# Masked-key sums by scans inside the expert block, and a context-matching layer as one pipeline over batches

**Profile.** How to read it: one execution, slowest core, us unless ns; L and a number is a source line. 1 busy time by engine, 2 the same in 40 slices (tenths; PEclk the granted TensorE clock), 3 DMA queues, 4 the chain that set the end, 5 groups by cost and what they waited for, 6 DMA issues and landing times. The chain is left out here.

```text
span 3019.7 us, 35730 instructions
## 1 busy us (share of the span) xinstructions
PE 2470.8 (82%) x11480; PEld 1571.6 (52%) x11480; DVE 1522.5 (50%) x4453; ACT 950.0 (31%) x2193; POOL 563.2 (19%) x700
## 2 busy tenths in 40 slices
PE   6799963569629999999669977685995799689999
PEld 3334432446415666666436654273583233368888
DVE  5277755542455555555431124334455678465555
ACT  3256632122234545445311112101123477300100
POOL 3022200034302222222112220002353221000000
PEclk9889986679859999999869987786997899889999
DMA  6532100411220000000022330002524522000001
GB/s 222 179 84 69 54 6 5 143 47 64 86 106 1 1 1 1 1 1 1 26 94 90 119 119 0 5 12 72 145 78 147 151 80 64 21 11 18 18 18 36
DMA packets 156495, 180.99 MB, mean 60 GB/s; under 512 B 19076, under 2 KB 133904, under 8 KB 155916
## 3 DMA queue, kind: packets, MB, share of 16 engines
q1 hardware_dynamic: 135368, 132.17, 14.0%
q0 software_dynamic: 14176, 40.08, 4.2%
q10 hardware_dynamic: 6768, 6.45, 0.6%
HBM read 133.50 MB, written 45.14 MB: 59 GB/s over the span
## 5 line engine op out<-in xcount | busy, mean ns | idle before, releaser
L2080 POOL TENSOR_SCALAR L1a_prob<-L1a_prob,L1a_rec 128x128 f32<-128x128 f32 (+3 forms) x128 | 143.5, 1121 | 493.3 <-DVE L1a_rec L2004 484.3
L543 DVE CUSTOM_DVE_ANT_0 L0at_junk<-L0at_sq,L_neg_q 128x512 bf16<-128x512 f32 x256 | 167.8, 688 | 79.9 <-PE L0at_sq L440 79.9
L1984 DVE CUSTOM_DVE_ANT_0 L1a_prob<-L1a_sq,L1x_am 128x128 f32<-128x128 f32 (+3 forms) x256 | 112.7, 486 | 153.3 <-PE L1a_sq L1864 153.3
L539 DVE TENSOR_REDUCE L3at_rowmax<-L3at_sq 128x1 f32<-128x512 f32 x256 | 161.2, 684 | 52.6 <-PE L3at_sq L440 51.8
L2486 PE MATMUL L3fm_pp<-L3f_w,norm 128*128 128x256 f32 x768 | 168.5, 380 | 0.0
L2486 PE MATMUL L3fm_pp<-L3f_w,L3fm_hT 128*128 128x256 f32 x768 | 168.3, 383 | 0.0
L2094 ACT ACTIVATE L1a_prob<-L1a_prob,L1a_neg 128x128 f32<-128x128 f32 (+3 forms) x256 | 140.2, 550 | 88.9 <-DVE L1a_en L1994 88.9
L590 ACT ACTIVATE L0at_prob<-L0at_sk 128x512 f32<-128x512 f32 x256 | 139.2, 598 | 65.2 <-PE L0at_sk L467 63.5
L2486 PEld LDWEIGHTS L3fm_pp<-L3f_w,L3fm_hT 128*128 128x128 f32 x768 | 147.5, 192 | 21.1 <-issue 0.6
L2486 PEld LDWEIGHTS L3fm_pp<-L3f_w,norm 128*128 128x128 f32 x768 | 145.4, 191 | 19.4
L590 ACT ACTIVATE L3at_prob<-L3at_sk 128x512 f32<-128x512 f32 x256 | 134.4, 602 | 43.3 <-PE L3at_sk L464 42.9
(11 more groups left out here) (559 smaller groups left out, 4922.1 us busy)
## 6 DMA issues: line engine op xcount, KB each, us to landing
L1f_wa<-in_L_w SPq DMA_DIRECT2D x8, 1024.0 KB, 9.4
L1f_wd<-in_L_w SPq DMA_DIRECT2D x8, 1024.0 KB, 6.0
L0at_qs<-q_parts SPq DMA_DIRECT2D x96, 64.0 KB, 2.4
L0at_ks<-k_parts SPq DMA_DIRECT2D x96, 64.0 KB, 2.4
token_rows<-norm SPq DMA_DIRECT2D x3, 2048.0 KB, 8.9
L3at_qs<-q_parts SPq DMA_DIRECT2D x96, 64.0 KB, 2.3
L3at_ks<-k_parts SPq DMA_DIRECT2D x96, 64.0 KB, 2.3
L3f_w<-in_L_W SPq DMA_DIRECT2D x24, 256.0 KB, 2.8
```

What stands on the lines that cost most here:

```text
L539: ins = nc.vector.tensor_reduce(dst, sq[k % NS][:, :], AX.X, ALU.max)
L543: ins = nc.vector.tensor_tensor_reduce(junk[:, k % 2, :], sq[k % NS][:, :], masks["neg_q"][:, (n // NG) * QT + t, :], 1.0, 3.0 * BIG, ALU. ...
L1984: nc.vector.tensor_tensor_reduce(prob[:, n % 2, h, tri_at(t)], sq[h][:, AT[t]:AT[t] + (t + 1) * P], am[:, n // NP, tri_at(t)], 1.0, 3.0 * BIG,
L2080: ins = nc.gpsimd.tensor_scalar(u, u, rec[:, 1, t:t + 1], None, ALU.mult)
```

**Old kernel.**

| what | value |
|---|---|
| median of 3 runs | 3021.33 us |
| profiled execution, its own time | 3021.46 us |
| profiled execution, span of the trace | 3019.7 us |
| TensorE matmul (PE) busy | 2470.8 us, 82% |
| VectorE (DVE) busy | 1522.5 us, 50% |
| ScalarE (ACT) busy | 950.0 us, 31% |
| GpSimd (POOL) busy | 563.2 us, 19% |
| mean granted TensorE clock | 0.89 |

**Task.**

```python
def L1_xattn(x, ctx):                        # 16 heads of 64
    s = where(causal, q @ k.T / sqrt(64), -1e5) + additive_mask
    return (softmax(s) @ v) @ W_O + b_O      # q, k, v = projections with biases
def L2_xattn(enc, dec):                      # enc = layernorm(x), dec = ctx
    Sim = (enc @ w1)[:, :, None] + (dec @ w2)[:, None, :] + (enc * w3) @ dec.T + b_sim
    hq = softmax(Sim, axis=2) @ dec
    Batt = softmax(max(Sim, axis=2), axis=1)             # over the 512 rows of a batch
    hc = Batt @ enc                                      # one row for a batch
    return concat(enc, hq, enc * hq, enc * hc) @ W_qv + b_qv
x = x + L0_xattn(layernorm(x), ctx); x = x + L0_experts(layernorm(x))
x = x + L1_xattn(layernorm(x), ctx); x = x + L1_experts(layernorm(x))
x = x + L2_xattn(layernorm(x), ctx); x = x + L2_experts(layernorm(x))   # router first
x = x + L3_xattn(layernorm(x), ctx); x = x + L3_mixture(layernorm(x))
```

**Modification.** The stage that builds the masks is gone. A class, Causal, does its work on VectorE and ScalarE between the tiles of the first layer's expert block. It keeps, for every position, the largest masked score and the sum of the masked exponentials, and the sum of the context columns weighted by them, each by a scan from the last key backwards. The attention multiplies its value weights with these column sums, where it multiplied the values with the masked exponentials. The attention's weights are loaded into the buffer of the experts' second weights as soon as the last tile has used them. Its value bias is added at the end, and its output bias on GpSimd. In the third layer the four stages and the router become one function, encode, whose engines go over the batches one after another, each batch at several steps at once; the part of the weights that multiplies enc * hc is scaled by hc and added to the part for enc. The product with w1 is taken on VectorE. Its weights are loaded beside the experts of the layer ahead.

```diff
+class Causal:
...
+    def load(self, queue):
+        queue.wait_ge(*self.free)
+        queue.dma_start(self.mb[:, :, :].rearrange("p b n -> p (b n)"), self.addm.partition_broadcast(P)
+                        ).then_inc(self.s_ld, 16)
+        queue.dma_start(self.tri[:, :], self.tri_d).then_inc(self.s_ld, 16)
...
+    def constants(self, nc, dve):
+        self.own = InOrder(dve, self.s_own)
...
+        self.own.after(nc.vector.memset(self.ucT[:, :, :, 0:1], 0.0))
+        dve.wait_ge(self.s_ld, 32)
+    def largest(self, nc, dve, b):
+        own, im = self.own, self.im
+        own.after(nc.vector.tensor_tensor(self.av[:, :], self.mb[:, b, ::-1], self.shift[:, :].to_broadcast([P, S]), ALU.add))
+        own.after(nc.vector.tensor_tensor_scan(im[:, 1:S + 1], self.av[:, :], self.av[:, :], BIG, ALU.max, ALU.max))
+        nc.vector.tensor_tensor(self.e[:, 0, :], im[:, 0:S], im[:, 1:S + 1], ALU.subtract)
+        nc.vector.tensor_tensor(self.e[:, 1, :], self.av[:, :], im[:, 1:S + 1], ALU.subtract).then_inc(self.s_low, 1)
+    def exps(self, nc, act, b):
+        act.wait_ge(self.s_low, b + 1)
+        nc.scalar.activation(self.e[:, :, :], self.e[:, :, :], ACT.Exp).then_inc(self.s_e, 1)
+    def weigh(self, nc, dve, b):
+        dve.wait_ge(self.s_e, b + 1)
+        nc.vector.tensor_tensor_scan(self.su[:, 1:S + 1], self.e[:, 0, :], self.e[:, 1, :], 0.0, ALU.mult, ALU.add)
+        for c in range(DC):
+            last = nc.vector.tensor_tensor(self.prod[:, c, :], self.cT[:, c, b * S:(b + 1) * S][:, ::-1], self.e[:, 1, :],
+                                           ALU.mult)
+        self.own.after(last)
+    def sums(self, nc, dve, b):
+        for c in range(DC):
+            last = nc.vector.tensor_tensor_scan(self.ucT[:, c, b, 1:S], self.e[:, 0, 0:S - 1], self.prod[:, c, 0:S - 1], 0.0,
+                                                ALU.mult, ALU.add)
+        self.own.after(last)
+    def columns(self, nc, dve, b):
+        r = slice(b * QT, (b + 1) * QT)
+        eye = self.ident[:, :].unsqueeze(1).to_broadcast([P, QT, P])
+        for k, row in enumerate((self.im, self.su)):
+            last = nc.vector.tensor_tensor(self.pick[:, k, :].rearrange("p (t j) -> p t j", t=QT),
+                                           row[:, 0:S][:, ::-1].rearrange("p (t j) -> p t j", t=QT), eye, ALU.mult)
+        self.own.after(last)
+        for k, col in enumerate((self.sufmax, self.usum)):
+            last = nc.vector.tensor_reduce(col[:, r], self.pick[:, k, :].rearrange("p (t j) -> p t j", t=QT), AX.X, ALU.add)
+        self.own.after(last)
+        for t in range(QT):
+            lo = tri_at(t).start
+            if t:
...
+            if later:
...
+                sp.dma_start(dst, src).then_inc(done, 16)
         @block.gpsimd
         def _(pool):
...
+                if causal is not None and s >= FIRST and s < FIRST + B * PERIOD:
+                    b, phase = (s - FIRST) // PERIOD, (s - FIRST) % PERIOD
+                    if phase == 0:
+                        causal.largest(nc, dve, b)
+                    if phase == 4:
+                        causal.weigh(nc, dve, b)
+                    if phase == 6:
+                        causal.sums(nc, dve, b)
+                    if phase == 8:
+                        causal.columns(nc, dve, b)
                 if s < N:
...
+def attend64(nc, name, xT, cT, weights, masks, x, oT, ident):
...
-                    for t in reversed(range(QT)):
-                        last = nc.tensor.matmul(bank[:, 0:(t + 1) * P], v[:, n % 2, t, :], uT[:, b, tri_at(t)],
-                                                start=(t == QT - 1), stop=(t == 0), skip_group_check=True)
+                    for c in range(DC):
+                        last = nc.tensor.matmul(bank[:, :], w[2][:, c, p * P:(p + 1) * P], ucT[:, c, b, :],
+                                                start=(c == 0), stop=(c == DC - 1))
...
+            dve.wait_ge(*loaded)
             nc.vector.tensor_scalar(bqk[:, 0, :], bqk[:, 0, :], scale, None, ALU.mult).then_inc(s_bq, 1)
-            for t in range(NT):
-                last = nc.vector.tensor_tensor(x[:, t, :], x[:, t, :], bo[:, :], ALU.add)
-            own.after(last)
...
         def _(pool):
+            pool.wait_ge(*loaded)
+            for t in range(NT):
+                nc.gpsimd.tensor_tensor(x[:, t, :], x[:, t, :], bo[:, :], ALU.add).then_inc(s_bo, 1)
...
+def encode(nc, name, xn, xnT, cT, crow, arrived, weights, x, xd, s_xd, logits, ident, ones):
...
+                sp.dma_start(rows(xd[g * S:(g + 1) * S, :]), xn[:, g * QT:(g + 1) * QT, :]).then_inc(s_xd, 16)
+        @block.gpsimd
+        def _(pool):
+            pool.wait_ge(*loaded)
+            for t in range(NT):
+                nc.gpsimd.tensor_tensor(x[:, t, :], x[:, t, :], bb[:, :], ALU.add).then_inc(s_b, 1)
...
+            def attend(b):
+                pe.wait_ge(s_at, turns(b))
...
+            def largest(b):
+                pe.wait_ge(s_mx, b + 1)
+                if b >= 3:
+                    pe.wait_ge(s_lg, b - 2)
+                nc.tensor.matmul(small[0:1, 0:P], mx[:, b:b + 1], ident[:, :], start=True, stop=True).then_inc(s_bt, 1)
+            def to_all(b):
+                pe.wait_ge(s_nm, b + 1)
+                nc.tensor.matmul(small[:, P:P + 1], ones[0:1, :], nm[0:1, b:b + 1], start=True, stop=True).then_inc(s_bb, 1)
+            def attended(b):
+                pe.wait_ge(s_batt, b + 1)
+                nc.tensor.matmul(small[:, P + 1:P + 2], ones[:, :], bs[:, b:b + 1], start=True, stop=True)
+                for c in range(DC):
+                    for t in range(QT):
+                        m = b * QT + t
+                        last = nc.tensor.matmul(small[:, P + 2 + c:P + 3 + c], xn[:, m, c * P:(c + 1) * P],
+                                                batt[:, m:m + 1], start=(t == 0), stop=(t == QT - 1))
+                last.then_inc(s_hc, 1)
...
+            def project(b):
+                pe.wait_ge(s_xh, DC * (b + 1))
+                pe.wait_ge(s_wc, b + 1)
...
+                    for c in range(DC):
+                        nc.tensor.matmul(out, hqT[:, b % 2, c, i], w[:, DC + c, :], start=(c == 0), stop=False)
+                    for c in range(DC):
+                        nc.tensor.matmul(out, xhT[:, b % 2, c, i], w[:, 2 * DC + c, :], start=False, stop=False)
+                    for c in range(DC):
+                        last = nc.tensor.matmul(out, xnT[:, c, n], wc[:, b % 2, c, :], start=False, stop=(c == DC - 1))
+                    last.then_inc(s_p, 1)
...
+            pe.wait_ge(*loaded)
+            pe.wait_ge(*arrived)
+            scores(0)
+            for b in range(B + 2):
+                if b + 1 < B:
+                    scores(b + 1)
+                if b < B:
+                    largest(b)
+                    turn(b)
+                    to_all(b)
+                    attend(b)
+                    attended(b)
+                if b >= 2:
+                    turn_norm(b - 2)
+                if 1 <= b <= B:
+                    project(b - 1)
+                if b >= 2:
+                    router(b - 2)
         @block.vector
...
+            def weigh(b):
+                dve.wait_ge(s_hc, b + 1)
+                own.after(nc.vector.reciprocal(rec[:, b:b + 1], small[:, P + 1:P + 2]))
+                own.after(nc.vector.tensor_scalar(hc[:, b, :], small[:, P + 2:P + 2 + DC], rec[:, b:b + 1], None, ALU.mult))
+                for c in range(DC):
+                    last = nc.vector.scalar_tensor_tensor(wc[:, b % 2, c, :], w[:, 3 * DC + c, :], hc[:, b, c:c + 1],
+                                                          w[:, c, :], ALU.mult, ALU.add)
+                last.then_inc(s_wc, 1)
...
+            for b in range(2):
+                enter(b)
+            own_part(0)
+            score_rows(0)
+            own_part(1)
+            for b in range(B + 2):
+                if b >= 3:
+                    keep_logits(b - 3)
+                if b + 1 < B:
+                    score_rows(b + 1)
+                if b < B:
+                    minus_largest(b)
+                if b >= 2:
+                    spread(b - 2)
+                if b < B:
+                    keep_largest(b)
+                if b + 2 < B:
+                    enter(b + 2)
+                    own_part(b + 2)
+                if b >= 2:
+                    normalize(b - 2)
+                if b < B:
+                    product(b)
+                    weigh(b)
+                if 1 <= b <= B:
+                    add(b - 1)
+            keep_logits(B - 1)
         @block.scalar
...
+            shared = st.sb("shared", [P, 8 * 4 * D])
+            w64 = [shared[:, k * 8 * D:(k + 1) * 8 * D].rearrange("p (c n) -> p c n", c=DC) for k in range(3)]
+            wo64 = shared[:, 3 * 8 * D:].rearrange("p (a d) -> p a d", d=D)
...
-            causal_masks(nc, "L1m", a, *masks, ident)
```

(243 more changed lines are left out.)

247 lines of the change are left out of this document (65 added, 182 removed).

**Effect.** Change in run time: -4.5%.

The changed kernel takes 2885.74 us (median; 2885.05 to 2886.51) where the kernel before took 3021.33 us. The ratio is 0.9553, with a 95% interval from 0.9541 to 0.9565: 135.6 us less. The profiled execution has a span of 2884.7 us, against 3019.7.

The account below looks back on a forecast made before the run. The prediction took TensorE to bound the kernel almost wherever the change acts. Its terms, 61 + 14 + 3 - 5 + 53 = 126 us less, gave 2895 us, with a range of 2865 to 2928.

Parts of the forecast that it names:

- The gap: Between first experts and second layer's attention, 838 to 902 us, TensorE works 11.60 of 64.00 us; removing this takes 61 us off.
- The 3 us kept for the hand-over: Time left over between the experts' block and the second layer's attention when the idle stretch there goes: 3 us.
- The scans in the experts: VectorE's scans in the experts' block come in bursts and wait for their loads: 5 us added.
- the shorter sum: Second layer's attention: the masked sum's four matmuls become two of 512, about 0.43 us in each of 32 pairs, 14 us less.
- the bias: Second layer's attention: moving the bias to GpSimd frees some 3 us at the start.
- The third layer: Third layer's attention, norm and router: 233 us become 180 by dropped work and pipelined batches, 53 us less.
- 10 + 12 + 18 = 40 us: Third layer, beside TensorE's 140 us of work: 10 us to start, 12 to drain, 18 for waits between engines.
- The way to end slower: Bursts stall TensorE in each experts' tile, 100 us more, and low-clock chains cost 90 us: some 3130 us; chance of slower 0.03.
- Its second half: Third layer's pipeline runs its chains one batch after another at the low clock of 0.61 to 0.62: 90 us more.

**Why the prediction was right in its sum and wrong in two of its terms.**

The main cause of the 135.6 us: two stretches in which TensorE stood waiting were shortened. Some 61 us are the stretch between the first experts and the second layer's attention, in which masks were built and weights loaded while TensorE worked for 11.60 of 64 us. Some 74 us are the third layer: about 45 because its batches now overlap, which takes away waits and the slower matmuls that went with them, and about 28 left for dropped work, early loads and borders of stages. With the third layer alone put back to its old stages the kernel took 2961.44 us, 75.7 above the changed kernel and 60.5 below the one before.

- **The gap (61 us taken off): right.** From the last up-matmul (the experts' first product) of the first experts to the first matmul of the attention 111.2 us became 49.9, 61.3 less. The weights are asked for at 811 to 829 us, behind the results' loads, and the attention starts at 843.2. The 3 us kept for the hand-over came out as 1.4 us from TensorE's last work on the results to the attention, and 1.7 us more for the collection ahead of it (46.8 to 48.5).
- **The scans in the experts (5 us added): right in size.** They cost 3.6 us, 2.2 of them at the start, where VectorE waited 3.45 us for the loads of the masks (from the first gather of rows to the first up-matmul it is 1.8 us more, 5.9 to 7.7). VectorE's 43 us more in that stretch (82.64 against 39.85) went into its idle time; TensorE stayed busy for 156 of 156 us.
- **The attention (14 us for the shorter sum, 3 for the bias): wrong.** It took 584.4 us before and 584.6 after, from its first matmul to its last addition. The step that failed is that TensorE's busy time of 532.88 in 538 us makes it the only limit. The saving itself came: by columns the 2.32 us give 0.46 us less rather than the 0.43 that the prediction took, and 0.44 was measured. But the loop had a second limit, longer by 0.05 us: GpSimd scales the second head's probabilities in 4.75 us, and 11.16 us of other engines' work lie between two scalings, 15.91 us in all, a pair's time before and after. The trace of the kernel before had a sign of it: over 30 pairs the weight loads of the transposes behind that scaling waited 18.5 us for GpSimd. What TensorE saved became a wait of 0.41 us for GpSimd. With the longest of GpSimd's four scalings left out the changed kernel took 2866.25 us, 19.5 less, at 15.42 us a pair; the kernel before, with the same left out, took 3020.83 us, no change beyond noise, at 15.86 us a pair. Of the bias's 3 us nothing shows: from the attention's first matmul to the first of a masked sum it is 7.9 us before and 8.3 after.
- **The third layer (53 us): right in kind, too small.** TensorE's remaining work was put at 140 us at the high clock and measured 138.1 at a mean granted clock of 0.92; at the high clock alone it would be less, so the match is partly luck. The mis-sized term is the waiting, put at 10 + 12 + 18 = 40 us; TensorE is idle for 21 us there, and the whole took 158.5 us where 180 were forecast. With the batches run one after another by the same matmuls the kernel took 2933.74 us, 48 more than the changed one, so that the overlap carries more than half of this part.
- **The sum:** 17 us too much in the attention and 21 too little in the third layer nearly cancel, so that 126 us forecast came close to the 135.6 measured partly by luck.
- **The way to end slower,** by bursts of scans that stall TensorE and chains run at the low clock, did not come about. Its second half is real in kind all the same, at about half of the 90 us that the prediction gave it: the third layer with its batches in turn ran at a mean granted clock of 0.84 in place of 0.92, and its 568 matmuls took 156.5 us in place of 138.1.

In the changed kernel the two longest waits left in that layer, 4.12 us each, show that price. Its timeline of the third layer, near the end, where the norm of the last batch but one is followed by the projection of the last, with the same four matmuls first after a wait and then in a full stream:

```profile
1897.36 1.97 PE L2285 MATMUL L2e_tp<-ident,norm 128*128 128x128 f32 x8 [4.12 <-DVE norm L2404]
1899.12 1.91 PE L2272 MATMUL L2e_ring<-L1y_wqv,L2e_hqT 128*128 128x256 f32 x4
...
1903.23 1.03 PE L2272 MATMUL L2e_ring<-L1y_wqv,L2e_hqT 128*128 128x256 f32 x4
```

After 4.12 us of waiting for the norm they take 1.91 us at a granted clock of 0.52 (1899.0 to 1902.3 us), and 1.03 us at 1.00 (1902.4 to 1911.0): the two levels of the clock, 1.2 and 2.4 GHz. The Trainium skill, in "TensorE: Matmul & The Clock Gate", section "HAM oscillation — how this bites in real kernels", describes the like in a loop that waits for its loads: the wait between two groups of matmuls throttles the array again, and the next group starts cold, at the low clock. The traces here agree: with the batches in turn, 25.6 us more idle time came with 18.4 us more time of the same matmuls.

**What to carry to other kernels.**

An engine that is busy all the time is not proof that its work is the only limit: look for the ring of dependencies that closes over the other engines, and for waits that are nearly due, such as weight loads that wait while the matmuls still run. If both are level, a cut must take from both: here 0.44 us taken from TensorE alone earned nothing, 1.56 us taken from GpSimd alone 0.05 us a pair, and both together 0.49. Where TensorE's clock falls around its waits, idle time costs more than itself, so filling the waits with another batch's work can earn more than the waits: here 25.6 us of idle time went together with 18.4 us of slower matmuls. Work that moves into another engine's idle time can be nearly free: 43 us of it cost 3.6 us here.

**What the runs showed of the hardware that was not expected.**

GpSimd scales a 128x512 float32 tile by a column in 1562 ns, VectorE the same form in 480 ns; the four tiles of a head take 4.75 and 1.27 us. The lines of the changed kernel in the attention:

```profile
L2098 POOL TENSOR_SCALAR L1a_prob<-L1a_prob,L1a_rec 128x512 f32<-128x512 f32 x30 | 46.9, 1562 | 2.8
...
L2027 DVE TENSOR_SCALAR L1a_prob<-L1a_prob,L1a_rec 128x512 f32<-128x512 f32 x30 | 14.4, 480 | 0.0
```

The Trainium skill, in "GPSIMD Engine Reference", section 4.1 "Engine selection", calls GpSimd about half as fast as VectorE with two inputs and roughly at line rate with one. The measurement decides: with one tensor and one column it takes 3.3 times as long here. VectorE's own traffic does not explain it: in one pair of the changed kernel's trace the four scalings run from 1038.41 to 1043.16 us, the 128x512 one last, and VectorE stood idle from 1040.48 to 1042.83.

A scan over 511 columns takes 1206 ns on VectorE, a product of two tiles over 512 columns 684 ns. The Trainium skill, in "DVE: opcode table, instruction layouts, handler registers and perf-mode slots", section 6 "Datapath and trigger behaviour", says that this scan runs at half throughput; 1.8 times the product's time comes near it. The lines of the changed kernel in the experts and the collection (line, form, count, busy us, mean ns):

```profile
L1293 DVE TENSOR_TENSOR_SCAN L1x_ucT<-norm 128x511 f32<-128x511 f32 x8 | 9.3, 1206 | 0.0
...
L1301 DVE TENSOR_TENSOR norm<-norm,ident 128x512 f32<-128x512 f32 x8 | 5.1, 684 | 0.0
```
